# Gate rows as four products on column groups of 32, copied by ScalarE, then summed and spread by one product

## The edit

For each group the four products over `k` no longer accumulate into all 128 rows of the bank. Product `k` takes 32 columns of `gw` (16 for B and 16 for C) and writes rows 32k to 32k+31. ScalarE copies the bank into `gate_row` (`take_parts`). One more product with the 0/1 matrix `pick` sums the four parts and spreads them over 64 rows for each gate (`gate_sums`), and `gate_sigmoid` goes on from there. `pick` is made by VectorE in `constants` at the start. The orders of TensorE and ScalarE change around it: the gate rows of group 1 are formed at the end of group 0.

```diff
@@ -466,7 +471,17 @@
 
                 if g >= 1:
                     pe.wait_ge(gate_ready, g)
-                product(g, bank(GB), gw, P, 0).then_inc(gate_summed, 1)
+                for k in range(MT):
+                    if k % 2 == 0:
+                        pe.wait_ge(xcv_ready, 2 * g + k // 2 + 1)
+                    last = nc.tensor.matmul(bank(GB)[k * 32:(k + 1) * 32, :], lhsT=gw[:, k * P + 48:k * P + 80],
+                                            rhs=xcv[g % 2][:, k * GRP:(k + 1) * GRP], start=True, stop=True)
+                last.then_inc(gate_parts, 1)
+
+            def gate_sums(g):
+                pe.wait_ge(parts_ready, g + 1)
+                nc.tensor.matmul(bank(GB), lhsT=pick[:, :], rhs=gate_row[:, :], start=True, stop=True)\
+                    .then_inc(gate_summed, 1)
 
             def time_step(g, m):
                 if m % 2 == 0 and (g or m == 0):
...
@@ -483,15 +498,20 @@
 
                 nxt = g + 1 < GROUPS
                 same_set = nxt and g % GPS == 0
-                if nxt and g != GPS - 1:
+                if g == 0:
                     project(0, g + 1, 0)
                     project(0, g + 1, 1)
-                gate_rows(g)
-                if g == 2:
+                    gate_rows(g)
+                    pe.wait_ge(pick_ready, 1)
+                    project(0, g + 1, 2)
+                    gate_sums(g)
+                    project(0, g + 1, 3)
+                elif g == 2:
+                    project(0, g + 1, 0)
+                    gate_rows(g)
                     turn_maxima(0, 2, OB)
-                if g == 0:
-                    project(0, g + 1, 2)
-                    project(0, g + 1, 3)
+                    project(0, g + 1, 1)
+                    gate_sums(g)
                 time_step(g, 0)
                 if same_set and g:
                     project(0, g + 1, 2)
...
@@ -508,7 +528,9 @@
                     spread_maximum(0, 2, OB)
                 if g == 0:
                     project(1, g, 2)
+                    gate_rows(g + 1)
                     project(1, g, 3)
+                    gate_sums(g + 1)
                 elif g == GPS - 1:
                     project(1, g, 0)
                     pe.wait_ge(xnT_ready, 8)
...
@@ -729,12 +752,16 @@
                 A(silz[g % 2][:, p * PAIR:(p + 1) * PAIR], ps[:, b * BANK:(b + 2) * BANK], ACT.Silu)\
                     .then_inc(silz_ready, 1)
 
-            def gate_sigmoid(g):
-
-                act.wait_ge(gate_summed, g + 1)
+            def take_parts(g):
+                act.wait_ge(gate_parts, g + 1)
                 if g >= 1:
                     act.wait_ge(b_spread, 32 * g)
                     act.wait_ge(c_spread, 32 * g)
+                A(gate_row[:, :], bank(GB), ACT.Copy).then_inc(parts_ready, 1)
+
+            def gate_sigmoid(g):
+
+                act.wait_ge(gate_summed, g + 1)
                 v = gate_row[:, :]
                 link(A(v, bank(GB), ACT.Tanh, scale=0.5))
                 A(v, v, ACT.Identity, scale=gate_half, bias=gate_half).then_inc(gate_ready, 1)
...
@@ -756,10 +783,15 @@
                 crossing = g == GPS - 1
                 if nxt and not crossing:
                     last_tap(g + 1, 0)
+                    if g:
+                        take_parts(g)
                     last_tap(g + 1, 1)
+                if g == 0 or not nxt:
+                    take_parts(g)
+                if g == 0:
+                    last_tap(g + 1, 2)
                 gate_sigmoid(g)
                 if g == 0:
-                    last_tap(g + 1, 2)
                     last_tap(g + 1, 3)
                     silu_x(g + 1)
                 nc.scalar.preload_act_table_set("softplus")
...
@@ -798,6 +830,8 @@
                     silu_x(g + 1)
                 if g:
                     silu_z(g, 0)
+                else:
+                    take_parts(g + 1)
                 silu_z(g, 1)
                 if not nxt:
                     nc.scalar.preload_act_table_set("gelu_and_others")
...
@@ -904,6 +938,12 @@
                 step(V.memset(minus_magic, -MAGIC))
                 V.memset(one_row[:, :], 1.0).then_inc(consts_ready, 1)
                 dve.wait_ge(consts_ready, 1)
+                dve.wait_ge(ident_ready, 1)
+                link(V.tensor_reduce(kind_rows, ident[:, :].rearrange("p (k h n) -> p h n k", k=4, h=2)[:, :, 0],
+                                     AX.X, ADD))
+                V.tensor_scalar(pick[:, :].rearrange("p (h n) -> p h n", h=2),
+                                kind_rows.unsqueeze(2).broadcast_to([P, 2, 64]), 1.0, None, MUL)\
+                    .then_inc(pick_ready, 1)
 
             def analyse(s):
```

More of the change, by code:

```diff
@@ L84, in build @@
         one_row = sb("one_row", P)
-        small = sb("small", 248)
+        pick = sb("pick", P)
+        small = sb("small", 250)
         ps = ctx.enter_context(nc.psum_tensor("ps", [P, 8 * BANK], fp32))
@@ L135, in build @@
         gate_half = cut(1)
+        kind_rows = cut(2)
         c98 = cut(1)
@@ L201, in build @@
         silz_ready = sem("silz_ready")
+        gate_parts = sem("gate_parts")
+        parts_ready = sem("parts_ready")
+        pick_ready = sem("pick_ready")
         gate_summed = sem("gate_summed")
```

## What the kernel has to compute

```python
x_ssm = einsum('bli,oi->blo', x_conv, W_x)          # x_conv: tokens x 512
Bm, Cm, dt_in = x_ssm[..., :16], x_ssm[..., 16:32], x_ssm[..., 32:]
dt = softplus(einsum('bli,oi->blo', dt_in, W_dt) + b_dt)
alpha = sigmoid(dt * 0.1)
B_gate = sigmoid(mean(Bm, axis=-1))                 # one number for each token
gated = (1.0 - alpha) * B_gate * x_conv
_, h = associative_scan(combine, (clip(alpha, 0.01, 0.99), gated), axis=1)
C_gate = sigmoid(mean(Cm, axis=-1))                 # one number for each token
y = (h * C_gate + D * x_conv) * silu(z)
out = einsum('bli,hi->blh', y, W_out)
```

## Where the time went without the edit

| | before |
|---|---|
| median of three runs, us | 279.98 |
| profiled execution, its own time, us | 281.13 |
| its span, us | 279.3 |
| TensorE matmul busy, us (share) | 221.1 (79%) |
| TensorE weight load busy, us (share) | 118.0 (42%) |
| VectorE busy, us (share) | 239.8 (86%) |
| ScalarE busy, us (share) | 148.4 (53%) |
| GpSimd busy, us (share) | 55.0 (20%) |
| share of the chain that ended last: TensorE, VectorE, ScalarE | 47%, 38%, 5% |
| gate products (L460, `gw`), 32 instructions, busy us | 16.1 |
| time-step products (L460, `fold`), 128 instructions, busy us | 56.1 |

### One profiled run, no edit

The page is one execution under the profiler, slowest core; times in us unless marked ns, Lnnn a source line. Parts: engine busy times, 40 slices in busy tenths (PEclk is TensorE's granted clock), DMA queues, the critical chain, the costliest instruction groups (busy, mean ns, idle before and its releaser), DMA issues.

```text
span 279.3 us, 2468 instructions
## 1 busy us (share of the span) xinstructions
PE 221.1 (79%) x738; PEld 118.0 (42%) x740; DVE 239.8 (86%) x490; ACT 148.4 (53%) x157; POOL 55.0 (20%) x49
## 2 busy tenths in 40 slices
PE   0000596999999999979999969999999758943885
PEld 0000343444444445423444424446888643312664
DVE  4999999999889899069699689789959987998995
ACT  0100013627453799592743699698601247995950
POOL 1000003000066500505416000000011300005993
PEclk9999999989999999999999988999999977995799
DMA  6999970000030001100010100300000000000133
GB/s 226 254 220 289 373 242 0 0 4 0 0 75 0 1 9 31 38 0 0 1 38 0 38 0 2 75 0 0 1 2 0 0 1 0 2 0 1 75 114 115
DMA packets 8350, 15.56 MB, mean 56 GB/s; under 512 B 1648, under 2 KB 3952, under 8 KB 8336
## 3 DMA queue, kind: packets, MB, share of 16 engines
q1 hardware_dynamic: 7408, 14.05, 17.0%
q10 hardware_dynamic: 928, 1.34, 2.3%
HBM read 11.20 MB, written 2.10 MB: 48 GB/s over the span
## 4 chain that ended last, share of the span: by engine, by line
PE 47%; DVE 38%; issue 7%; ACT 5%; DMA 2%; POOL 1%; SPq 0%; DVEq 0%; ACTq 0%; POOLq 0%
PE ps L460 25%; PE ps L450 11%; PE ps L478 6%; DVE small L1256 6%; DVE arena L1052 4%; DVE arena L950 3%; DVE wave L1279 2%; DVE small L1011 2%; DVE lh L950 2%; DVE img L1271 2%; DMA img<-in_x 2%; PE ps L437 2%; ACT arena L750 1%; DVE wave L925 1%; DVE wave L924 1%
## 5 line engine op out<-in xcount | busy, mean ns | idle before, releaser
L450 PE MATMUL ps<-xnT,winT 128*128 128x512 f32 x128 | 59.5, 612 | 3.0 <-DVE arena L1052 3.0
L460 PE MATMUL ps<-arena,fold 128*128 128x512 f32 x128 | 56.1, 592 | 0.0
L1052 DVE SCALAR_TENSOR_TENSOR arena<-ps,par,arena 128x510 f32<-128x510 f32 (+2 forms) x48 | 35.2, 745 | 12.4 <-ACT arena L702 11.2
L450 PEld LDWEIGHTS ps<-xnT,winT 128*128 128x128 f32 x128 | 24.2, 194 | 35.1 <-issue 26.9
L460 PEld LDWEIGHTS ps<-arena,fold 128*128 128x128 f32 x128 | 24.2, 190 | 29.7 <-issue 29.7
L349 POOL TENSOR_TENSOR small<-small 128x4 f32<-128x4 f32 x8 | 8.9, 1113 | 113.5 <-DVE small L1019 113.5
L478 PE MATMUL ps<-woutT,wave 128*128 128x256 f32 x128 | 28.0, 379 | 0.0
L425 PE MATMUL ps<-small,ones_blk 128*128 128x3 f32 (+2 forms) x10 | 2.4, 340 | 30.4 <-DVE lh L950 30.4
L360 POOL TENSOR_TENSOR arena<-arena,gates 128x512 f32<-128x512 f32 x10 | 13.3, 1359 | 66.7 <-DVE arena L1099 34.2
L478 PEld LDWEIGHTS ps<-woutT,wave 128*128 128x128 f32 x128 | 24.3, 190 | 4.2 <-issue 1.0
L1091 DVE TENSOR_TENSOR_SCAN arena<-arena 128x256 f32<-128x256 f32 x32 | 20.1, 676 | 2.7 <-ACT arena L751 2.3
(11 more groups left out here) (122 smaller groups left out, 336.4 us busy)
## 6 DMA issues: line engine op xcount, KB each, us to landing
img<-in_x SPq DMA_DIRECT2D x4, 512.0 KB, 5.8
w_raw<-in_w_t SPq DMA_DIRECT2D x2, 1024.0 KB, 14.6
gates<-gate_row SPq DMA_DIRECT2D x16, 128.0 KB, 2.3
out<-img SPq DMA_DIRECT2D x7, 256.0 KB, 2.1
wave<-in_wd ACTq DMA_DIRECT2D x6, 192.0 KB, 12.4
wave<-in_wd SPq DMA_DIRECT2D x6, 192.0 KB, 13.7
arena<-in_w_x SPq DMA_DIRECT2D x1, 1024.0 KB, 19.6
arena<-in_w_dt_t SPq DMA_DIRECT2D x1, 1024.0 KB, 21.8
```

What stands on the lines that cost most here:

```text
L450: last = nc.tensor.matmul(bank(X0 + m % 2 if part == 0 else DZ[m]), lhsT=winT[:, c:c + P], rhs=xnT[:, k * NTOK + g * GRP:k * NTOK + (g + 1 ...
L460: last = nc.tensor.matmul(out, lhsT=w[:, k * stride + at:k * stride + at + P], rhs=xcv[g % 2][:, k * GRP:(k + 1) * GRP], start=k == 0, sto ...
L1052: ins = V.scalar_tensor_tensor(dst[:, :, j:], src[:, :, 0:SIDE - j], w, dst[:, :, j:], MUL, ADD)
```

## A guess before measuring

TensorE and ScalarE, working hand in hand, were taken to bound the kernel where the change acts. The terms 3.0 + 1.7 - 0.3 + 2.9 + 1.7 gave 9.0 us more: 289.0 us, range 285.0 to 292.5 us.

## On the chip

Run time went up by 4.5%.

With the change the kernel takes 292.18 us, the median of four runs (291.52 to 294.42). The runs of before beside it have a median of 280.12 us (278.80 to 280.85, four runs). The ratio is 1.045, with a 95% interval of 1.038 to 1.052: slower, by 12.1 us between the medians. The ratio is one of means, 292.6 against 280.0 us. Ratios are of fast runs: of all that follow, one run, of 284.25 us, counts as slow.

A forecast was written before the change was run, and what follows sets the result against it.

The forecast's parts named there:

- The direction: Whole kernel: slower by over 0.5% at chance 0.92, within 0.5% at 0.03, faster by over 0.5% at 0.05.
- The wait in group 1: Group 1's summing product waits for the ScalarE copy behind the last decay; time steps start 3.0 us later.
- The wait in group 3: Group 3's summing product waits for the ScalarE copy behind the weight quantisation; time steps start 2.9 us later.
- The clock behind the gaps: After the TensorE gaps in groups 1 and 3 the granted clock is low, charged at 1.7 us each.
- The gain in group 0: Group 0's time steps start near 77.8 instead of 78.4 us, held by VectorE's taps: 0.6 us gained.
- The gain in group 2: In group 2 the change gains 0.3 us.
- The narrow products: Each group's four narrow products, with overlap not shown by any row, take 2.1 us of 3.43.
- The prediction's way to the other side: Narrow products overlap fully, copies come in time, clock never drops: each group keeps 1.7 us, 273.5 us; faster, chance 0.05.

## Looking back

### Why the prediction was wrong, and what of it held

The main cause: TensorE, which works through its instructions in order, was made to wait for a ScalarE copy that stood behind other work in ScalarE's order. The summing products of groups 1 and 3 began after 4.79 and 4.40 us of idleness, and TensorE ran at half its clock (0.50) behind each gap. With the two copies moved forward and all the added work kept, the kernel took 281.17 us instead of 292.18, and its ratio to the kernel before was 1.003 (0.999 to 1.007).

The prediction was 289.0 us, in a range of 285.0 to 292.5 us, or 9.0 us above before. The direction and the two waits held; the size was 3 us short. The median of 292.18 us lies inside the range, but the measured ratio of 1.045 on the 279.98 us of before gives 292.6 us, just outside it.

- **The wait in group 1** (predicted: copy ended near 101.0 us, sum near 101.9, time steps 3.0 us late). It held nearly: the copy ended at 101.35 us. At full clock the time steps would have started at 102.26 (101.40 + 0.86) against 98.88 before, 3.4 us late. Moving this copy alone brought the kernel to 285.89 us.
- **The wait in group 3** (predicted 2.9 us, behind the weight quantisation). It held: the time steps started at 181.10 us, 9.97 us behind the 171.13 of before. 6.1 us of that was the lag that the groups before had left and 1.0 us came from the slow sum, which leaves 2.9 us. Moving this copy alone shortened the gap from 4.40 to 0.70 us and brought the kernel to 287.84 us.
- **The clock behind the gaps** (predicted 1.7 us for each). This is the term that failed, in group 1. I took the cost of one low stretch of before, 3.5 us at a granted clock of 0.53, for every gap. Behind the gap of group 3 the size was right: 1.0 us in the sum and 0.8 us in the time steps (14.69 us against 13.90). The reason was not: the clock there had already fallen during the narrow products, before the gap of 4.40 us, and when the gap was cut to 0.70 us the sum still took 2.08 us. Behind the gap of group 1 the clock was 0.50 from 101.4 to 106 us and 0.60 from 106 to 108 us. The sum lost 1.0 us and the sixteen time-step instructions 2.2 us (9.19 against 7.03): 3.2 us, not 1.7. With eight more matmul instructions put into each gap the sum of group 1 started just as late, the clock stayed at 1.00, and the kernel took 287.94 us. The slip was to take one observed stretch as the price of any gap. The profile before had others: the clock was at 0.50 for 3.4 us from 230.7 us, and for 10 us from 251 us, where TensorE had work about half the time.
- **The gain in group 0** (predicted 0.6 us, measured 0.2 us). VectorE's taps bound it, as forecast: the projection waited 1.42 us for them. But the last projection also stands behind the summing product, and the prediction left that out. It started at 76.36 us, 0.6 us behind the end of the taps (71.25 + 4.53 = 75.78 us), and that took back most of the gain.
- **The gain in group 2** (predicted 0.3 us, measured 0.45 us). It held. ScalarE reached the copy (143.14 us) while TensorE was in a projection (142.01 to 143.89 us).
- **The narrow products** (taken as 2.1 us) took 1.06 us for eight instructions, half of that. It moved nothing in groups 1 and 3, where the copy ended last. The Trainium skill, "TensorEngine Tiling (Array Packing)", section "Overview", gives up to four times the speed for a dimension of at most 32. The trace agrees: 3.60 us became 1.06 us, a factor of 3.4.

Measured, the terms come to 3.4 + 3.2 - 0.45 + 2.9 + 1.8 = 10.85 us (the gain of group 0 is inside the 3.4), which is 1.85 us above the predicted 9.0, and 1.5 us of that is the clock in group 1. The timelines show a lag of 10.77 us behind group 3; 0.4 us of it is gone at the end, so that the two profiled executions differ by 10.4 us. The medians differ by 12.1 us, and without these last 1.7 us the time would have been inside the range. The profiled execution of before (281.13 us) is 1.0 us above its median and that of after (291.52 us) is the fastest of its four. The four runs of after have spans of 289.7, 290.2, 290.4 and 292.6 us at mean granted clocks of 0.939, 0.935, 0.935 and 0.927. So the slower ones ran at a lower clock, but where in them that clock was low is not shown, and this last part stays open.

The prediction's way to the other side has a slip in its sum: four gains of 1.7 us from 279.98 us give 273.2 us, not 273.5.

The copy moved forward took the loss away and brought no gain over the kernel before. In that kernel TensorE still stood idle for 1.69, 1.43 and 1.25 us around the sums or narrow products of groups 0, 1 and 3.

### What to carry to other kernels

When a product is split into parts, an engine's copy and a second product, the wait between them lies inside TensorE's order. So first look in the other engine's timeline at when it will reach the copy, and place the copy there, ahead of long work that is not urgent. Here the long gaps cost TensorE twice, their own length and the slow instructions behind them; gaps of 1.25 to 1.7 us, met at full clock, cost only their length. Price the second from every low stretch of the profile, not from one, give it a range, and look at whether the clock was low before the gap. Faster matmuls are worth nothing to a sum that starts when the copy ends.

### What the runs showed of the hardware

Products that write different groups of 32 rows of a bank overlap, also in fp32, where each product is two instructions. Four products of 128 x 32 by 128 x 512 took 1.06 us at full clock, one product of 128 x 128 by 128 x 512 with the same number of moving columns about 0.86 us, and the weight loads of the narrow ones 0.11 us each.

The length of the low clock behind a gap varied. Behind 4.79 us of idleness it cost 3.2 us, behind 4.40 us, with the clock low already before it, 1.8 us, and behind 5.26 us (with the copy of group 1 alone moved) 2.4 us: 1.1 us in the sum and 1.3 us in the time steps (15.19 us against 13.90). In the kernels with early copies and short fillings idle times of 1.25 to 1.64 us before the sum were followed by sums of 1.12 to 1.13 us. The idle time of 2.60 us ahead of the gate products of group 3 stands in the kernel before, in the changed one and in the one with both copies early. In the kernel before the clock was at 0.50 from the start of the products (5.33 us instead of 3.60). In the changed one it fell about 0.4 us into the narrow products, which took 2.77 us. With both copies early it stayed at 1.00, and they took 1.91 us. In these kernels the fall and the return of the clock were not set by the length of the gap alone.
